# First MoE of a two-layer network: rows gathered by an inverse index, up weights copied to be stationary, rows normalised in the tile

**Profiler page.** One profiled execution on the slowest core, in us unless ns is written; L12 is line 12 of the kernel. 1 busy time (PEld: TensorE's weight loads), 2 busy tenths in 40 slices (PEclk: granted clock), 3 DMA queues, 4 the chain that ended last, 5 costly groups with the idle time before them and its releaser, 6 DMA issues. The chain is left out here.

```text
span 1029.2 us, 32458 instructions
## 1 busy us (share of the span) xinstructions
PE 689.0 (67%) x12408; PEld 471.8 (46%) x12409; DVE 527.9 (51%) x1664; ACT 294.7 (29%) x630; POOL 363.6 (35%) x624
## 2 busy tenths in 40 slices
PE   5773047888857033019999246999966379999992
PEld 4562047777757022006776143454535125455551
DVE  4661602222224057004544473999985857677673
ACT  4542011111121022004444131111113035665661
POOL 3775011111146001741111654555520134445532
PEclk9885556787868567559999666999987569999996
DMA  3002131111100870111111111000000423333330
GB/s 89 8 18 63 46 91 43 61 61 61 49 4 1 270 231 0 51 46 47 51 51 46 49 39 33 17 18 18 16 7 1 83 55 98 98 105 101 106 95 25
DMA packets 63908, 60.49 MB, mean 59 GB/s; under 512 B 12031, under 2 KB 57742, under 8 KB 63456
## 3 DMA queue, kind: packets, MB, share of 16 engines
q1 hardware_dynamic: 57792, 47.38, 15.0%
q0 software_dynamic: 6048, 12.26, 4.6%
HBM read 23.00 MB, written 14.84 MB: 37 GB/s over the span
## 5 line engine op out<-in xcount | busy, mean ns | idle before, releaser
L1488 POOL TENSOR_TENSOR l_kv<-l_qkv 128x512 f32<-128x512 f32 x64 | 71.0, 1132 | 59.1 <-DVE l_qkv L1584 59.1
L1850 PE MATMUL e_psH<-wac,e_xT 128*64 x184 | 90.9, 617 | 0.7 <-ACT e_xT L1910 0.6
L1852 PE MATMUL e_psH<-e_up_w,e_xT 128*64 128x512 f32 x184 | 90.9, 617 | 0.0
L1002 PE MATMUL n_psT<-ident,n_xn 128*128 128x128 f32 x96 | 20.4, 357 | 93.2 <-DVE n_xn L931 93.0
L1797 POOL DMA_INDIRECT e_row<-xe_dram,e_read_at x46 | 44.4, 964 | 72.8 <-DVE e_z L2037 44.5
L1525 PE MATMUL l_t<-l_kv,l_tri 128*128 128x512 f32 x128 | 62.7, 611 | 3.6 <-POOL l_kv L1488 2.4
L533 POOL TENSOR_TENSOR tb<-tinv,mb 128x128 f32<-128x128 f32 x64 | 24.3, 402 | 113.3 <-PE d_psY L543 113.3
L1802 POOL DMA_INDIRECT out<-e_z,e_write_at x46 | 46.5, 1012 | 48.0 <-ACT e_z L1927 37.6
L1002 PEld LDWEIGHTS n_psT<-ident,n_xn 128*128 128x128 f32 x96 | 13.6, 178 | 98.9 <-issue 54.3
L2030 DVE TENSOR_TENSOR e_h<-e_pre,e_psH 128x512 f32<-128x512 f32 x46 | 31.6, 688 | 41.9 <-ACT e_pre L1916 40.2
L1871 PE MATMUL e_psY<-vb,e_hT 128*64 x368 | 50.9, 282 | 2.9 <-DVE e_z L2037 2.5
(11 more groups left out here) (329 smaller groups left out, 1981.5 us busy)
## 6 DMA issues: line engine op xcount, KB each, us to landing
e_down_w<-vb SPq DMA_DIRECT2D x92, 128.0 KB
vk_now<-vk SPq DMA_DIRECT2D x16, 192.0 KB, 2.1
kq_now<-kq SPq DMA_DIRECT2D x16, 192.0 KB, 2.1
rows_dram<-zero SPq DMA_DIRECT2D x1, 2816.0 KB, 12.3
e_row<-rows_dram POOLq DMA_DIRECT2D x22, 128.0 KB, 2.5
outs_dram<-e_y SPq DMA_DIRECT2D x20, 128.0 KB, 1.8
l_xs<-xT_all SPq DMA_DIRECT2D x34, 64.0 KB, 1.8
xe_dram<-xe SPq DMA_DIRECT2D x1, 2080.0 KB, 12.1
```

The lines of the kernel that those rows point to most:

```text
L1002: mm = nc.tensor.transpose(psT[b][:, k * P:(k + 1) * P], xn[b][:, k], ident[:, :])
L1488: pool.tensor_tensor(kv[b][:, i].rearrange("p (h e d) -> p h e d", e=DH, d=DH), k.unsqueeze(2).broadcast_to([P, NH // 2, DH, DH]), spread( ...
L1850: nc.tensor.matmul(psH[g % 2][0:HALF, j], xT[g % 2][:, 0:HALF], wac[:, bass.ds(who[0][j], 1)].rearrange("p a f -> p (a f)"), start=True, s ...
L1852: mm = nc.tensor.matmul(psH[g % 2][HALF:P, j], xT[g % 2][:, HALF:P], up_w[g % 2][j][:, :], start=True, stop=True)
```

**Starting point.**

| what | value |
|---|---|
| median of 3 runs (lowest, highest) | 1033.48 us (1031.02, 1034.32) |
| the profiled execution: its time, its span | 1030.98 us, 1029.2 us |
| TensorE, VectorE, ScalarE, GpSimd busy | 689.0, 527.9, 294.7, 363.6 us |
| mean granted TensorE clock | 0.795 of full speed |
| closing of the delta rule | about 288 to 333 us |
| SyncE issues the MoE weights | 337.55 to 370.14 us |
| first normalisation and logits | 371 to 395.5 us |
| routing, first instruction to the end of the last scatter | 396.21 to 450.81 us |
| its 32 scatters (GpSimd, 0.97 us each and 0.30 between) | 410.33 to 450.81 us |
| tile loop, first load of rows to the last addition | 455.69 to 565.31 us |
| normalisation after it, with 32 gathers 1.25 us apart | 568.51 to 621.78 us |
| second MoE: first constant, gather indices ready | 795.73, 829.14 us |
| second MoE: statistics, aggregate, in a tile (VectorE) | 0.29, 0.18 us |
| second MoE: roots of 4 tiles, first to last operation | 902.88 to 905.22 us |

**Computes.**

```python
x = L0_attn_hidden_states
x = _layernorm(x + _L0_attn_ref(x, ...), axis=-1)   # gated delta rule, 4 heads, then RMS norm, gate, Wo
x = _layernorm(x + _L0_ffn_ref(x, ...), axis=-1)    # the MoE that the change acts on
x = _layernorm(x + _L1_attn_ref(x, ...), axis=-1)   # causal linear attention, 16 heads
x = _layernorm(x + _L1_ffn_ref(x, ...), axis=-1)    # MoE, top 2 of 8, silu(gate) * up

def _L0_ffn_ref(x, gate_w, w1, b1, w2, b2):         # w1 (8, 128, 512), w2 (8, 512, 128)
    x_flat = x.reshape(-1, D)
    router_probs = jax.nn.softmax(x_flat @ gate_w, axis=-1)
    expert_idx = jnp.argmax(router_probs, axis=-1)
    expert_w = jnp.take_along_axis(router_probs, expert_idx[:, None], axis=1)[:, 0]
    out = jnp.zeros_like(x_flat)
    for e in range(8):
        h = jax.nn.gelu(x_flat @ w1[e] + b1[e], approximate=False)
        y = h @ w2[e] + b2[e]
        out = out + jnp.where(expert_idx == e, expert_w, 0.0)[:, None] * y
    return out.reshape(Bb, Ss, D)
```

**Change tried.** The weights are issued in `stage_close_delta`, after its own; the fill with zeros and the copies of b1 across partitions go. `stage_single` replaces `stage_route` and `stage_tiles`: an inverse index is built with one-hot products, and each of 39 tiles gathers its rows from a copy of x in DRAM with one indirect DMA. VectorE copies the expert's up weights and b1 to a fixed buffer; they are the stationary operand, so the hidden layer comes out transposed, ScalarE adds the bias in Gelu, and the four transposes go. The residual, the statistics and the layer norm are done in the tile. `stage_fetch` then gathers the finished rows and transposes them. Buffers of the closing stage are kept for the whole kernel.

```diff
-def stage_close_delta(nc, io, sb):
+def stage_close_delta(nc, io, sb, w, v, router, w_in, v_in, router_in):
...
-                sp.dma_start(wo[:, :], io["L0_Wo"][:, :]).then_inc(w_in, 16)
+                sp.dma_start(wo[:, :], io["L0_Wo"][:, :]).then_inc(o_in, 16)
                 for h in range(H):
-                    sp.dma_start(nw[h * DV:(h + 1) * DV, :], io["L0_norm_w"].rearrange("(n a) -> n a", a=1)).then_inc(w_in, 16)
-                sp.wait_ge(w_in, 16 * (H + 1))
+                    sp.dma_start(nw[h * DV:(h + 1) * DV, :], io["L0_norm_w"].rearrange("(n a) -> n a", a=1)).then_inc(o_in, 16)
+                sp.wait_ge(router_set, 1)
+                for to, name in zip(router, ("L0_ffn_gate_w", "L1_ffn_Wr")):
+                    sp.dma_start(to[:, 0:E], io[name][:, :]).then_inc(router_in, 16)
+                f = io["L0_ffn_w1"].shape[2]
+                sp.dma_start(w["wa"][:, :, 0:f], io["L0_ffn_w1"].rearrange("e d f -> d e f")).then_inc(w_in, 16)
+                sp.dma_start(w["wb"][:, :, :], io["L0_ffn_w2"].rearrange("e (f p) d -> p (e f) d", p=P)).then_inc(w_in, 16)
+                sp.dma_start(w["b2"][:, :, :], io["L0_ffn_b2"].unsqueeze(0).broadcast_to([P, E, D])).then_inc(w_in, 16)
+                for i, name in enumerate(("L1_ffn_W1", "L1_ffn_W3")):
+                    f = io[name].shape[2]
+                    sp.dma_start(v["wac"][:, :, i * f:(i + 1) * f], io[name].rearrange("e d f -> d e f")).then_inc(v_in, 16)
+                sp.dma_start(v["wb"][:, :, :], io["L1_ffn_W2"].rearrange("e (f p) d -> p (e f) d", p=P)).then_inc(v_in, 16)
+                sp.wait_ge(o_in, 16 * (H + 1))
...
+                for i in range(2):
+                    ins = pool.memset(router[i][:, :], 0.0)
+                ins.then_inc(router_set, 1)
...
-def stage_route(nc, io, sb, tag, ways, rows_dram, zeroed, bias=None):
...
-def stage_tiles(nc, io, sb, tag, gated, rows_dram, out_dram, w_in, wa, wb, wc=None, b1=None, b2=None):
...
+TILES = (B * L + E * (P - 1)) // P
+
+
+def stage_single(nc, io, sb, tag, w_in, wa, wb, b2):
...
+                sp.dma_start(b1_rows[:, :], io["L0_ffn_b1"].rearrange("e (f p) -> (e f) p", p=P)).then_inc(b1_in, 16)
+                sp.wait_ge(weighed, 1)
+                sp.wait_ge(const, 2)
+                sp.dma_start(x_dram.rearrange("(n p) c -> p n c", p=P), xe[:, :, :]).then_inc(stored, 16)
+                for g in range(TILES):
+                    sp.wait_ge(n_done, g + 1)
+                    sp.dma_start(outs[:, g], z[:, g]).then_inc(sent, 16)
+                sp.wait_ge(sent, 16 * TILES)
...
+                pool.wait_ge(decoded, 1)
+                pool.wait_ge(stored, 16)
+                for g in range(TILES):
+                    if g >= ROWS:
+                        pool.wait_ge(z_done, g - ROWS + 1)
+                    pool.indirect_dma_start(out=row[g % ROWS][:, :], out_offset=None, in_=x_dram,
+                                            in_offset=bass.IndirectOffsetOnAxis(ap=read_at[:, g:g + 1], axis=0)).then_inc(row_in[g % ROWS], 16)
...
+                for e in range(E):
+                    mm = nc.tensor.matmul(ps_count[:, e:e + 1], sel[:, :, e], ones[:, 0:1], start=True, stop=True)
+                mm.then_inc(counted, 1)
+                nc.tensor.matmul(ps_place, before[:, :], sel[:, :, :].rearrange("p n e -> p (n e)"), start=True, stop=False)
+                pe.wait_ge(upto_done, 1)
+                nc.tensor.matmul(ps_total, ones[0:BLOCKS, :], upto[:, BLOCKS], start=True, stop=True).then_inc(counted, 1)
+                nc.tensor.matmul(ps_place, ones[0:BLOCKS, :], upto[:, 0:BLOCKS].rearrange("p n e -> p (n e)"), start=False, stop=True).then_inc(placed, 1)
+                for n in range(BLOCKS):
+                    pe.wait_ge(hot, n + 1)
+                    mm = nc.tensor.matmul(ps_found, at_pos[:, n], at_col[:, n], start=(n == 0), stop=(n == BLOCKS - 1))
+                mm.then_inc(found, 1)
...
+                def x_up(g):
+                    pe.wait_ge(row_in[g % ROWS], 16 * (g // ROWS) + 16)
+                    if g:
+                        pe.wait_ge(x_sb, g)
+                    nc.tensor.transpose(psX[:, 0:P], row[g % ROWS][:, 0:D], ident[:, :]).then_inc(x_ps, 1)
+
+                def up(g):
+                    pe.wait_ge(x_sb, g + 1)
+                    pe.wait_ge(up_in, g + 1)
+                    if g >= 2:
+                        pe.wait_ge(h_done, NF * (g - 1))
+                    for f in range(NF):
+                        mm = nc.tensor.matmul(psH[g % 2][:, f], up_w[g % 2][:, f * P:(f + 1) * P], xT[g % 2][:, :], start=True, stop=True)
+                    mm.then_inc(h_ps, 1)
+
+                def down(g, who):
+                    pe.wait_ge(h_done, NF * g + NF)
+                    if g >= 2:
+                        pe.wait_ge(y_done, g - 1)
+                    for f in range(NF):
+                        mm = nc.tensor.matmul(psY[g % 2][:, 0:D], hT[g % 2][:, f], wb[:, bass.ds(who * NF + f, 1)].rearrange("p a d -> p (a d)"),
+                                              start=(f == 0), stop=(f == NF - 1))
+                    mm.then_inc(y_ps, 1)
+
+                pe.wait_ge(w_in, 16 * 3)
+                pe.wait_ge(b1_done, 1)
+                pe.wait_ge(read, 1)
+                x_up(0)
+                x_up(1)
+                for g in range(-1, TILES + 1):
+                    if g + 1 < TILES:
+                        up(g + 1)
+                    if g >= 1:
+                        down(g - 1, expert(pe, g - 1))
+                    if 2 <= g + 3 < TILES:
+                        x_up(g + 3)
...
+                def copy_x(g):
+                    act.wait_ge(x_ps, g + 1)
+                    if g >= 2:
+                        act.wait_ge(h_ps, g - 1)
+                    act.activation(xT[g % 2][:, :], psX[:, 0:P], ACT.Copy).then_inc(x_sb, 1)
+
+                def gelu(g):
+                    if g >= 2:
+                        act.wait_ge(y_ps, g - 1)
+                    act.wait_ge(h_ps, g + 1)
+                    for f in range(NF):
+                        act.activation(hT[g % 2][:, f], psH[g % 2][:, f], ACT.Gelu, bias=up_w[g % 2][:, F + f:F + f + 1]).then_inc(h_done, 1)
+
+                def normalise(m):
+                    act.wait_ge(shifted, m + 1)
+                    for g in batches[m]:
+                        act.activation(z[:, g], z[:, g], ACT.Identity, scale=rs[:, g:g + 1], bias=shift[:, g:g + 1]).then_inc(n_done, 1)
+
+                copy_x(0)
+                copy_x(1)
+                normed = 0
+                for g in range(-1, TILES + 1):
+                    if g + 1 < TILES:
+                        gelu(g + 1)
+                    if 2 <= g + 3 < TILES:
+                        copy_x(g + 3)
+                    if normed < len(batches) and g - 4 >= batches[normed][-1]:
+                        normalise(normed)
+                        normed += 1
+                for m in range(normed, len(batches)):
+                    normalise(m)
...
+                link(v.tensor_reduce(top[:, :], lg[:, :, :], AX.X, ALU.max))
+                v.tensor_tensor(ex[:, :, :], lg[:, :, :], spread(top[:, :], E), ALU.subtract).then_inc(exped, 1)
+                link(v.tensor_tensor(eq[:, :, :], lg[:, :, :], spread(top[:, :], E), ALU.is_equal))
+                link(v.tensor_tensor(eq[:, :, :], eq[:, :, :], every(rank[:, :], BLOCKS), ALU.mult))
+                link(v.tensor_reduce(key[:, :], eq[:, :, :], AX.X, ALU.max))
+                v.tensor_tensor(sel[:, :, :], every(rank[:, :], BLOCKS), spread(key[:, :], E), ALU.is_equal).then_inc(selected, 1)
+                dve.wait_ge(exped, 2)
+                link(v.tensor_reduce(den[:, :], ex[:, :, :], AX.X, ALU.add))
+                v.reciprocal(xe[:, :, D], den[:, :]).then_inc(weighed, 1)
...
+                for n in range(BLOCKS):
+                    v.tensor_scalar(at_pos[:, n], pos_no[:, :], pos[:, n:n + 1], None, ALU.is_equal)
+                    v.tensor_scalar(at_col[:, n], col_no[:, :], col[:, n:n + 1], code[:, n:n + 1], ALU.is_equal, ALU.mult).then_inc(hot, 1)
+                dve.wait_ge(found, 1)
+                v.tensor_scalar(read_at[:, :], ps_found, float(B * L // 2), None, ALU.add).then_inc(decoded, 1)
...
+                def fetch(g):
+
+                    who = expert(dve, g)
+                    if g >= 2:
+                        dve.wait_ge(h_done, NF * (g - 1))
+                    v.tensor_copy(up_w[g % 2][:, :], wa[:, bass.ds(who, 1)].rearrange("p a f -> p (a f)")).then_inc(up_in, 1)
+                    return who
+
+                def add(g, who):
+                    rw = row[g % ROWS]
+                    dve.wait_ge(y_ps, g + 1)
+                    if g:
+                        dve.wait_ge(z_done, g)
+                    v.tensor_tensor(y[:, :], psY[g % 2][:, 0:D], b2[:, bass.ds(who, 1)].rearrange("p a d -> p (a d)"), ALU.add).then_inc(y_done, 1)
+                    dve.wait_ge(y_done, g + 1)
```

(162 more changed lines are left out.)

298 lines of the change are left out of this document (131 added, 167 removed).

**Outcome.** New time over old: 1.0523, so slower.

| | before | with the change |
|---|---|---|
| median of 10 runs (lowest, highest) | 1035.96 us (1030.07, 1056.90) | 1090.79 us (1082.01, 1113.67) |
| ratio to before, 95% interval | | 1.0523 (1.0469 to 1.0577) |
| profiled execution: its time, its span | 1030.98, 1029.2 us | 1083.63, 1081.9 us |
| TensorE, VectorE, ScalarE, GpSimd busy | 689.0, 527.9, 294.7, 363.6 us | 711.1, 536.9, 304.0, 354.4 us |
| mean granted clock | 0.795 | 0.763 |

What follows compares the result with a forecast made beforehand. The prediction took a serial tile loop, with TensorE and VectorE in turn at clock 0.67, to bound the change: 127 us lost against about 69 saved, sum +58, so 1092 us, range 1050 to 1120.

Steps and rivals of the forecast that it cites:

- 69 us saved in three places: First MoE: about 34 us from weight issues, 30 from routing, 10 from the third stage less 5 for the loop's tail.
- 127 us lost in the tile loop: First MoE's tile loop: 37 rounds and 5 us of filling make 234 us against 107 before.
- the serial round: Tile loop: up(g+3) waits for fetch(g+3) behind add(g), nothing overlaps; 5.0 us a round at full clock, 2.45 before.
- The pieces of the round: Tile loop: products, way to VectorE, additions and statistics, copy, way back and a share of roots sum to 5.0 us.
- the share of the roots: Tile loop: each round carries a quarter of the 2.34 us of roots.
- 5 us of filling: Tile loop: time added to 37 rounds of 6.2 us to make 234 us.
- The clock: Tile loop: TensorE under half busy, clock falls to 0.67; up and down go from 2.13 to 3.3 us, round 6.2.
- The weights: Before the first MoE: issues move into the 47 us closing stage, where SyncE idles after 291 us; about 34 us go.
- The routing: First MoE's routing: scatters go, an inverse index by the second MoE's steps is ready some 30 us earlier.
- The stage behind the loop: After the tile loop: 32 gathers of 1.25 us stay without arithmetic, 10 us less.
- the loop's tail: End of the tile loop: its longer tail returns 5 of the 10 us saved in the third stage.
- The strongest case for a faster kernel: Tile loop: overlap at some 2.4 us a tile, loop 94 us, kernel 951 us; faster by over 0.3%: 0.08.

**Why the prediction was right.**

The prediction was 1092 us, by 69 us saved in three places and 127 us lost in the tile loop; 1090.79 us was measured. Its range was 1050 to 1120 us. The way and the mechanism were right, several sizes were not. That the two numbers lie 1.2 us apart is partly luck: the sum started from 1033.5 us for the kernel before and added 58, and the medians are 1035.96 and 54.8 us more.

- **The main cause is the serial round.** It was read from the order of the queues: VectorE copies the up weights of tile g+2, then waits for the down product of tile g and adds; TensorE does up(g+2), down(g), up(g+3). The copy for g+3 stands behind the addition of g, up(g+3) waits for that copy, and down(g+1) stands behind up(g+3). So TensorE and VectorE work in turn, 6.18 us a round. The loop took 234.4 us for 39 tiles, against 106.9 for 40 before, +127.5 us, where +127 was forecast. With only the addition, and the statistics and roots with it, moved one tile back in VectorE's queue, the loop took 111.8 us and the kernel 968.31 us, 0.9355 (0.9299 to 0.9410) of the kernel before. The same work in another order was then faster than before the change, so the work was not the cause. The Trainium skill's page "PSUM — Partial Sum Buffer" (section "Engine vs sequencer instructions") says that the queues of ScalarE, VectorE and GpSimd are strictly first in, first out, and that matmuls keep their order; the timelines of both kernels agree.

- **The pieces of the round.** Forecast at full clock and without roots: 2.13 up and down, 0.21 to VectorE, 1.25 additions and statistics, 0.68 copy with its issue, 0.15 back, 4.42 us. Measured in a round at full clock: 2.03, 0.14, 1.22, 0.93, 0.09, 4.41 us. The copy with what stands ahead of it was undersized by 0.25 us: the copy took 0.43 us in 17 and 0.62 or 0.63 us in 20 of the 37 cases that can be read one by one. The ways between engines were oversized by 0.13 us, up and down by 0.10 and the additions and statistics by 0.03, so the sum held by luck. With the share of the roots (the inverse square roots of the layer norm, done every fourth round between aggregate and copy) and the low clock a round of 6.2 us was forecast, and 36 rounds took 6.18 us each. The forecast had 37 rounds and 5 us of filling; with 36 rounds the filling and the last two tiles took 11.8 us. With the copy put right behind the additions the loop took 152.2 us; its rounds without roots took 3.36 us at full clock, where the pieces left on the chain come to 3.37. So a round is the sum of what stands on that chain.

- **The clock.** The forecast took 0.67 from the closing stage of the delta rule, and over the loop it was 0.68. That it fell was right; the close agreement has luck in it, as TensorE was busy 68% of the time in that stage and 56% in the loop. The up products of a tile take 1.13 us at 2.4 GHz and 2.05 us at 1.2 GHz in the same loop, and after each of the nine waits for the roots, 4.39 to 4.53 us long, they took 2.05. With six needless products a round in TensorE's waits, the clock was 0.90, the loop 204.9 us and the kernel 1060.68 us, so at least about 30 of the 127.5 us were the clock's. An estimate of all of it, from this trace: at full clock a round would take 4.41 us and one in four 2.25 us more for the roots (8.39 against 6.14 us, both at the lower clock), 4.97 on average, against 6.18 measured, so 1.2 us a round or some 44 us. The forecast had 1.2 a round too, though with a slip: it took 3.3 us for up and down at that clock, where 2.13 / 0.67 is 3.2. The low clock was itself a result of the waits: with the addition one tile back it was 0.94 with no product added. "TensorE: Matmul & The Clock Gate" of the Trainium skill (section "What's actually happening") has the clock at half by default, with activity releasing it; the run with the needless products agrees, since more activity alone raised the clock.

- **The weights.** 34 us were forecast to go with the issues moved into the closing stage, and 33.6 went: 35.0 us from its last addition to the first statistics before, 1.4 after. The stage itself stayed at 47.7 us (47.6 before), with the DMA engines at 54%. With the issues put back into a block behind it the wait was 20.5 us and the kernel took 1116.99 us. What made up the remaining 14.5 us is not shown: the fill with zeros and the copies of b1, which went as well, were not put back.

- **The routing.** This was the term that was mis-sized: 30 us were forecast and 35.1 saved. The forecast laid the second MoE's steps over this one. They were shorter: 23.9 us from the first constant (365.04) to the gather indices (388.90), where the second MoE took 33.4 in the trace of before. That 8 experts in place of 28 pairs are the reason is likely, but no run shows it.

- **The stage behind the loop.** The forecast was 10 us less, of which the loop's tail returns 5. Net 6.9 us less was measured, from 57.8 to 50.9: the stage itself, from its first gather, went from 54.6 to 43.4 us, 11.2 less, and the way from the loop's last addition or aggregate to that gather grew from 3.2 to 7.5 us. The 32 gathers, 1.25 us apart, take 39.6 of the 43.4 us.

The savings came to 75.6 us, 7 more than forecast, and 0.8 us was lost in the other stretches. The strongest case for a faster kernel, rounds that overlap at 2.4 us and a kernel of 951 us, was not this kernel's case, but it is near what one place in a queue decides: 968.31 us with the addition one tile back, at 2.9 us a round.

**What to carry to other kernels.**

Write the queues of two engines that feed each other side by side, with their waits, and look for a loop through both before adding up busy times: a prefetch that stands behind the wait for the result it should hide is no prefetch. Work taken off TensorE (here four transposes a tile) is worth nothing if TensorE then waits; here the waits also lowered its clock, so that the remaining products took longer. Where a savings list is correct and the kernel is still slower, as here with 75 us saved and 127.5 lost, look for the one order that costs, not for a reason to drop the change.

**What the runs showed of the hardware.**

VectorE's copy of 128x516 float32 within SBUF took 0.43 us, or 0.62 to 0.63. In the kernel with the change 37 of the 39 copies have a row of their own. Each of the 20 longer ones began 0.56 or 0.57 us after GpSimd's gather instruction (0.94 us) and ended behind its end. Of the 17 shorter ones, 16 met no gather and one began 0.02 us before a gather's end. In the timeline of the kernel with the change:

```profile
525.14 0.94 POOL L1416 DMA_INDIRECT e_row<-xe_dram,e_read_at  x1 [7.17 <-DVE e_z L1583]
525.24 0.18 DVE L1586 BATCH_NORM_AGGREGATE e_mv<-e_stats 128x2 f32<-128x6 f32 x1
525.71 0.62 DVE L1573 COPY e_up_w<-wa 128x516 f32 x1 [0.29 <-DVE e_mv L1586]
...
530.74 0.94 POOL L1416 DMA_INDIRECT e_row<-xe_dram,e_read_at  x1 [4.65 <-DVE e_z L1583]
...
531.86 0.43 DVE L1573 COPY e_up_w<-wa 128x516 f32 x1 [0.85 <-DVE e_mv L1586]
```

The first copy ends at 526.33 us, 0.25 us after the gather's instruction; the second begins after the gather's has ended. With the copy right behind the additions, 36 of 37 took 0.43 us. In 29 of them the gather began before the copy ended, and in three the gather had begun first, 0.20 or 0.21 us earlier, as here:

```profile
508.24 0.94 POOL L1416 DMA_INDIRECT e_row<-xe_dram,e_read_at  x1 [2.90 <-DVE e_z L1583]
508.44 0.43 DVE L1573 COPY e_up_w<-wa 128x516 f32 x1 [0.47 <-ACT e_hT L1498]
```

The one longer copy (0.64 us) began 0.55 us after its gather. "SBUF — State Buffer" of the Trainium skill (section "SBUF: two separate sides") has VectorE, in its modes that use two ports, and GpSimd share one pair of ports, which the one that starts first holds for its whole instruction. That copy and gather can disturb each other fits the 20 longer copies. A hold for the gather's whole row does not: a copy that waited for its end would need 0.37 + 0.43 = 0.80 us by these rows, and 0.62 was measured, and the three copies that began 0.20 us into a gather lost nothing. Only copies that were still running in the last part of the gather's row lost time, 0.19 us each. What the gather does there is not shown, and no run took the gathers away.
